# A conditioned LSTM on one core: the first eight recurrent products and four projections on f32 weights, the split of Wh behind them

## The chip, the cores and the metric

The kernel runs on 1 core of one Trainium2 chip. The metric is the device time of one execution in microseconds (us), the median of several runs. TensorE (PE) multiplies, VectorE (DVE) and ScalarE (ACT) do elementwise work, GpSimd (POOL) reduces over partitions, SyncE (SP) issues DMAs.

## The reference

A batch of 32 sequences of 128 steps with 512 features goes through an LSTM of 512 hidden units; the input is added to its output. All tensors are f32. Wx and Wh are 512x2048, 4 MB each.

```python
def reference(x, cond_1024, L0_cond_Wx, L0_cond_Wh, L0_cond_b):
    ...
    xW = jnp.einsum('ntd,dg->ntg', x, Wx) + b
    def step(carry, xw_t):
        prev_h, prev_c = carry
        a = xw_t + prev_h @ Wh
        i = sigmoid(a[:, :H]); f = sigmoid(a[:, H:2*H])
        o = sigmoid(a[:, 2*H:3*H]); g = tanh(a[:, 3*H:])
        next_c = f * prev_c + i * g
        next_h = o * tanh(next_c)
        return ((next_h, next_c), next_h)
    ...
    return x + hs
```

## The kernel before

**Precision.** A value v is written as high + low, two f16 numbers of the value times a power of two. A product takes three matmuls: high x high, high x low, low x high. The powers come from the largest absolute value of each tensor: `weight_top` (DVE) and `weight_sum` (ACT, a bound from a sum) over the columns, a maximum over partitions on POOL, `exponent` and `power_over` on DVE. `weight_hi` (ACT, L299) and `weight_lo` (DVE, L406) write the halves of a weight into `wx_part` and `wh_part`; x is split per chunk of four steps by `x_hi` and `x_lo`, h per step.

**Tiling.** The contraction of 512 is cut into M = 4 parts of 128 partitions. A matmul has 32 columns of the array as its stationary operand (128x32: the 32 batch rows) and streams 512 weight columns; J = 4 of them lie side by side in the array and write the four partition groups of one PSUM bank (128x512: 4 hidden blocks of 32 rows, 4 gates of 128). So a projection (`product`, L644) or a recurrent product (`recurrent`, L654) of one step is 3 x 4 x 4 = 48 matmuls. Four banks hold the gates of four steps; a fifth is for matmuls on zeros (`warm_in`, 4 matmuls each), whose results nobody reads.

**The order on each engine is written by hand;** each engine runs its own list in order and waits on semaphores.

- TensorE, opening: five matmuls that open the banks (`open_bank`), projections of steps 0 to 2 by parts of Wx as its halves are split (144 matmuls), then, after `fix(0)`, the recurrent product of step 0 by parts of Wh (48) with 72 matmuls on zeros in it. Then a loop: projection of step s + 3, recurrent product of step s + 1. The first half of the recurrent product waits for half of `hT`, the second for the other half, the last third for the low part.
- ScalarE in a step (L331): sigmoid of i and f, tanh of g, sigmoid of o, tanh of c in two halves, `seed` (the bias times the scales, written into the bank of step s + 4), in some steps `x_hi`.
- VectorE in a step (L477): `fc`, `ig`, `c` in two halves, then twice the high part of h and its transpose into `hT`, then h itself, its low part and transpose, the output `out_buf`, then one job for later chunks (`x_lo`, `x_scales`, `x_max_of`, `x_turn_of`).
- `fix` (L471): the first three projections are made before Wh's scale is known; `fix(s)` multiplies their bank by `first_ratio` and adds the bias.
- SP's queue: x of chunk 0, Wx in quarters with h0 and x of chunk 1 between them, Wh in quarters with x of chunk 2 after the first, bias, x of chunk 3, residuals; later the output of each chunk, the last chunk in two halves.

In VectorE's opening both weights are done ahead of step 0:

```python
            for m in range(3):
                weight_lo(wh_raw, wh_part, wh_scale, m, wh_hi_ready, wh_lo_ready)
            fix(0)
            power_over(unscale[:, 0:1], i32v(seed_scale[:, 0:1]), 0).then_inc(step_scales_ready, 1)
            weight_lo(wh_raw, wh_part, wh_scale, 3, wh_hi_ready, wh_lo_ready)
            fix(1)
```

## Time and profile before

| | |
|---|---|
| median of 3 runs | 721.06 us (719.53 to 721.78) |
| the profiled execution | 720.11 us, its span 718.3 us |
| TensorE busy | 680.6 us (95%), 12453 matmuls |
| VectorE, ScalarE busy | 514.3 us (72%), 324.1 us (45%) |
| first sigmoid of step 0 | 53.24 us |
| last output ready | 714.93 us |

The profile is one execution; times in it count from the span's start. "Busy" of TensorE includes matmuls that overlap in the array, so the mean duration of one (381 ns) is not the pace at which they follow. A row of a timeline gives start, duration, engine, line, operation, output and inputs, the number merged into the row, and in brackets the idle time before it and what ended it.

### The profile page before, as it was taken

The page shows a single profiled execution, that of the slowest core. Times are in us where ns is not written, and L with a number is a line of the kernel's source. Part 1 is how long each engine was busy: PE and PEld are TensorE (multiplying, and loading weights), DVE is VectorE, ACT ScalarE, POOL GpSimd, SP SyncE. Part 2 cuts the span into 40 slices and gives each one's busy share as a digit, 9 for nine tenths or more (in the row PEclk, how much of TensorE's full clock was granted, in tenths as well). Part 3 has the DMA queues.
Part 4 walks back from the last instruction along what each step waited for, and adds up shares of the span by engine and source line. Part 5 has one row for each costly group of instructions (what it writes and reads, how often), then busy time and mean ns, then how long its engine had stood idle before and what let it go on. Part 6 is the DMA issues. An engine that isn't in the chain of part 4 may idle for free.

```text
span 718.3 us, 30612 instructions
## 1 busy us (share of the span) xinstructions
PE 680.6 (95%) x12453; PEld 326.2 (45%) x12453; DVE 514.3 (72%) x1901; ACT 324.1 (45%) x859; POOL 13.3 (2%) x42
## 2 busy tenths in 40 slices
PE   1659999999999999999999999999999999999996
PEld 0224444444444444444444444444444444444442
DVE  5978777677777777776767777777777776777664
ACT  3854354444444443544444444444443544444442
POOL 1000000000000000000000000000000000000000
PEclk9979999999999999999999999999999999999999
DMA  8800111110111111001111110111111111111100
GB/s 305 269 1 18 44 44 44 44 32 26 30 44 44 44 44 40 24 25 42 44 44 44 44 29 26 33 44 44 44 44 34 27 26 44 44 29 30 29 16 16
DMA packets 57295, 34.09 MB, mean 47 GB/s; under 512 B 6464, under 2 KB 56256, under 8 KB 56256
## 3 DMA queue, kind: packets, MB, share of 16 engines
q1 hardware_dynamic: 57280, 33.91, 16.8%
q8 instruction: 7, 0.11, 0.1%
q14 instruction: 8, 0.07, 0.0%
HBM read 25.49 MB, written 8.39 MB: 47 GB/s over the span
## 4 chain that ended last, share of the span: by engine, by line
PE 93%; ACT 2%; DVE 2%; DMA 1%; SPq 1%; issue 0%; POOL 0%; ACTq 0%; DVEq 0%
PE gates L639 47%; PE gates L632 45%; DMA wx_raw<-in_L_cond_Wx_dram 1%; PE gates L673 1%; ACT wx_part L301 1%; DVE wh_part L409 1%; ACT wh_part L296 1%; SPq L209 0%; SPq L238 0%; SPq L235 0%; DVE wx_max L404 0%; DVE gates L473 0%; DVE x_max L417 0%; DVE bias_first L401 0%; ACT if_act L339 0%
## 5 line engine op out<-in xcount | busy, mean ns | idle before, releaser
L632 PE MATMUL gates<-wx_part,x_part 128*32 128x512 f16 x6144 | 356.2, 381 | 19.7 <-ACT wx_part L301 19.1
L639 PE MATMUL gates<-wh_part,hT 128*32 128x512 f16 x6144 | 355.5, 380 | 10.7 <-DVE gates L473 10.7
L632 PEld LDWEIGHTS gates<-wx_part,x_part 128*32 128x32 f16 x6144 | 165.0, 97 | 189.7 <-issue 22.9
L639 PEld LDWEIGHTS gates<-wh_part,hT 128*32 128x32 f16 x6144 | 155.9, 97 | 188.7 <-DVE hT L504 37.9
L339 ACT ACTIVATE if_act<-gates,unscale 128x256 f32<-128x256 f32 x128 | 60.7, 474 | 340.0 <-PE gates L639 340.0
L484 DVE TENSOR_TENSOR fc<-if_act,c 128x128 f32<-128x128 f32 x128 | 37.4, 292 | 132.2 <-ACT if_act L339 132.2
L500 DVE SCALAR_TENSOR_TENSOR h_part<-tc,h_scale,o_act 128x64 f16<-128x64 f32 x254 | 67.1, 264 | 32.2 <-ACT tc L348 32.2
L328 ACT ACTIVATE gates<-bias_units,seed_scale 128x512 f32<-128x512 f32 x124 | 83.2, 671 | 0.0
L348 ACT ACTIVATE tc<-c 128x64 f32<-128x64 f32 x256 | 59.9, 309 | 30.8 <-DVE c L490 30.8
L504 DVE STREAM_TRANSPOSE hT<-h_part 128x64 f16<-128x64 f16 x254 | 62.3, 245 | 8.7
L343 ACT ACTIVATE o_act<-gates,unscale 128x128 f32<-128x128 f32 x128 | 63.0, 492 | 0.0
L490 DVE TENSOR_TENSOR c<-fc,ig 128x64 f32<-128x64 f32 x256 | 46.4, 223 | 4.4
L511 DVE SCALAR_TENSOR_TENSOR h_part<-h,h_scale,h_part 128x128 f16<-128x128 f32 x127 | 44.7, 352 | 4.5
L341 ACT ACTIVATE g_act<-gates,unscale 128x128 f32<-128x128 f32 x128 | 46.3, 362 | 0.0
L520 DVE TENSOR_TENSOR out_buf<-h,x_res 128x128 f32<-128x128 f32 x128 | 43.2, 338 | 0.0
L515 DVE STREAM_TRANSPOSE hT<-h_part 128x128 f16<-128x128 f16 x127 | 39.5, 311 | 4.4
L486 DVE TENSOR_TENSOR ig<-if_act,g_act 128x128 f32<-128x128 f32 x128 | 37.4, 292 | 0.0
L426 DVE STREAM_TRANSPOSE x_turn<-x_raw 128x512 f32<-128x512 f32 x32 | 35.8, 1119 | 0.0
L316 ACT ACTIVATE x_part<-x_turn,x_scale 128x256 f16<-128x256 f32 x62 | 30.5, 492 | 4.9 <-issue 4.9
L507 DVE TENSOR_TENSOR h<-tc,o_act 128x128 f32<-128x128 f32 x128 | 32.0, 250 | 0.5 <-ACT tc L348 0.5
L457 DVE SCALAR_TENSOR_TENSOR x_part<-x_turn,x_scale,x_part 128x256 f16<-128x256 f32 x62 | 29.2, 472 | 0.0
L267 POOL PARTITION_ALL_REDUCE x_top<-x_max x31 | 10.9, 350 | 611.7 <-DVE x_max L417 611.7
(67 smaller groups left out, 142.1 us busy)
## 6 DMA issues: line engine op xcount, KB each, us to landing
x_raw<-in_x_dram SPq DMA_DIRECT2D x128, 64.0 KB, 2.0
x_res<-in_x_dram SPq DMA_DIRECT2D x128, 64.0 KB, 1.9
out_dram<-out_buf SPq DMA_DIRECT2D x124, 64.0 KB, 1.6
wx_raw<-in_L_cond_Wx_dram SPq DMA_DIRECT2D x4, 1024.0 KB, 7.4
wh_raw<-in_L_cond_Wh_dram SPq DMA_DIRECT2D x4, 1024.0 KB, 14.4
bias_units<-in_L_cond_b_dram SPq DMA_DIRECT2D x4, 64.0 KB, 15.0
out_dram<-out_buf SPq DMA_DIRECT2D x8, 32.0 KB, 1.6
h_in<-in_cond_dram SPq DMA_DIRECT2D x4, 16.0 KB, 4.2
```

The lines of the kernel that those rows point to most:

```text
L328: act.activation(gates[:, s % PB, :], bias_units[:, :], ACT.Copy, scale=seed_scale[:, k % 2:k % 2 + 1]).then_inc(seeded, 1)
L339: act.activation(if_act[:, u, :, :].rearrange("p a c -> p (a c)"), bank[:, 0:2 * P], ACT.Sigmoid, scale=back).then_inc(if_ready, 1)
L341: act.activation(g_act[:, u, :], bank[:, 3 * P:4 * P], ACT.Tanh, scale=back).then_inc(g_ready, 1)
L343: act.activation(o_act[:, u, :].rearrange("p (a x) -> p x a", a=M), bank[:, 2 * P:3 * P].rearrange("p (x a) -> p x a", a=M), ACT.Sigmoid, ...
L348: act.activation(of_blocks(tc[:, u, :], f), of_units(c[:, u, :], f), ACT.Tanh)\
L490: nc.vector.tensor_tensor(out=of_units(c[:, u, :], f), in0=of_units(fc[:, :], f), in1=of_units(ig[:, :], f), op=ALU.add).then_inc(c_ready, 1)
L500: nc.vector.scalar_tensor_tensor(out=h_part[:, HI, mine], in0=tc[:, u, mine], scalar=to_h, in1=o_act[:, u, mine], op0=ALU.mult, op1=ALU.mu ...
L504: nc.vector.transpose(hT[:, 1 - u, HI, MW * f:MW * f + MW, :].rearrange("p m b -> p (m b)"), h_part[:, HI, mine]).then_inc(hT_hi_ready, 1)
L511: nc.vector.scalar_tensor_tensor(out=h_part[:, LO, :], in0=h[:, :], scalar=to_h, in1=h_part[:, HI, :], op0=ALU.mult, op1=ALU.subtract).the ...
L520: nc.vector.tensor_tensor(out=out_buf[:, k % 2, r, :].rearrange("p (x a) -> p x a", a=M), in0=h[:, :].rearrange("p (a x) -> p x a", a=M), ...
L632: last = nc.tensor.matmul(gates[Q * j:Q * j + Q, s % PB, :], x_part[:, a, s % CH, m, :], unit_block(wx_part, b, m, j), start=False, stop=F ...
L639: last = nc.tensor.matmul(gates[Q * j:Q * j + Q, s % PB, :], hT[:, s % 2, a, m, :], unit_block(wh_part, b, m, j), start=False, stop=stop, ...
```

## The change

- **Opening.** The projections of steps 0 to 3 (`x_full`) and the recurrent product of step 0 (`h_full_product`) are matmuls on the f32 weights as loaded and on f32 transposes of x and h (`x_first`, `hT_full`), one matmul in place of three: 64 and 16 of them. They wait for the quarters' DMAs alone, and for four banks that ScalarE seeds with the bias first. Scales of chunk 0 are 1; `fix`, the split of h0 and x of chunk 0 and their scale chains are gone. Wx is still split ahead of step 0, all but the low parts of its last quarter.
- **Steps 0 to 7.** The recurrent products of steps 1 to 7 are 16 f32 matmuls each (`first_recurrent`); no low part of h is made. The largest value of Wh, its scale and its split are spread over the steps: on ScalarE by `step` (sums in steps 0 to 2, two half quarters of high parts in each of steps 3 to 6), on VectorE by `first_jobs` and `wh_pieces`. Step 8 is the first on the split Wh (`first_split`), and from it on all is as before.
- **Queues.** ScalarE issues the DMAs of the first x chunk and of the bias, and two of the four last outputs; SP issues the rest. The last chunk is stored as three steps and one.

`WH_SHARE` is now the part of Wh's third quarter that ScalarE sums. `half(q)` is half q % 2 of quarter q // 2.

```diff
-WH_SHARE = 512
+MAX_SEED_EXP = 60
+WH_SHARE = 1536
...
+                ends = known(i) and chunk_of(i, k) == NCH - 1
+                for a, b in ((0, CH - 1), (CH - 1, CH)) if ends else ((0, CH),):
                     sp.wait_ge(out_ready, CH * chunk_of(i, k) + b)
-                    for j in range(J):
+                    for j in range(J // 2 if ends and b == CH else J):
...
+                if known(i) and now < 2:
+                    weight_sum(wh_raw, wh_part, now, 0, G * H, wh_max[:, now:now + 1], wh_sums_ready)
+                if known(i) and now == 2:
+                    weight_sum(wh_raw, wh_part, now, 0, WH_SHARE, wh_max[:, now:now + 1], wh_sums_ready)
+                if known(i) and 3 <= now < 3 + M:
+                    if now == 3:
+                        act.wait_ge(wh_scale_ready, 1)
+                    for q in (2 * (now - 3), 2 * (now - 3) + 1):
+                        weight_hi(wh_raw, wh_part, wh_scale, q, wh_hi_ready)
+                if r == 1 and not (known(i) and now == 1):
                     x_hi(i, k + 1, 1)
                 if r == 3:
...
-            act.sem_inc(seeded, PB)
+            for j in range(J):
+                act.dma_start(x_raw[Q * j:Q * j + Q, 0, :, :], x_units[0, j, :, :, :])\
+                   .then_inc(x_raw_loaded[0], 16)
+            for j in range(J):
+                act.dma_start(bias_units[Q * j:Q * j + Q, :].rearrange("p (g c) -> p g c", g=G),
+                              bias_rows[j, :, :].partition_broadcast(Q)).then_inc(bias_loaded, 16)
             act.wait_ge(spare_ready, 1)
             act.activation(spare[:, 2:3], spare[:, 0:1], ACT.Sigmoid)
+            act.wait_ge(opened, PB)
+            act.wait_ge(bias_loaded, 16 * J)
+            for s in range(PB):
+                act.activation(gates[:, s, :], bias_units[:, :], ACT.Copy).then_inc(seeded, 1)
             act.wait_ge(wx_in[1], 16)
             weight_sum(wx_raw, wh_part, 1, 0, G * H, wx_max[:, 1:2], wx_sums_ready)
-            first_hi()
             for m, a in ((2, 0), (3, G * H // 2)):
                 act.wait_ge(wx_in[m], 16)
                 weight_sum(wx_raw, wh_part, m, a, G * H, wx_max[:, m:m + 1], wx_sums_ready)
             act.wait_ge(wx_scale_ready, 1)
-            for m in range(M):
-                weight_hi(wx_raw, wx_part, wx_scale, m, wx_hi_ready)
-            for m, a in ((1, 0), (2, 0), (3, WH_SHARE)):
-                act.wait_ge(wh_in[m], 16)
-                weight_sum(wh_raw, wh_part, m, a, G * H, wh_max[:, m:m + 1], wh_sums_ready)
-            act.wait_ge(wh_scale_ready, 1)
-            for m in range(M):
-                weight_hi(wh_raw, wh_part, wh_scale, m, wh_hi_ready)
-            x_hi(0, 1, 0)
+            for q in range(2 * M):
+                weight_hi(wx_raw, wx_part, wx_scale, q, wx_hi_ready)
+                if q == 1:
+                    first_hi()
...
+            act.wait_ge(out_ready, T)
+            for j in range(J // 2, J):
+                act.dma_start(out_units[NCH - 1, j, :, CH - 1:CH, :],
+                              out_buf[Q * j:Q * j + Q, (NCH - 1) % 2, CH - 1:CH, :])\
+                   .then_inc(out_stored[(NCH - 1) % 2], 16)
...
+            def first_jobs(s):
+                if s == 0:
+                    for q in (6, 7):
+                        weight_lo(wx_raw, wx_part, wx_scale, q, wx_hi_ready, wx_lo_ready)
+                if s == 1:
+                    step_scales(0, 1)
+                    x_max_of(0, 2)
+                    x_turn_of(0, 2)
+                    weight_top(wh_raw, 3, 0, HALF, wh_max[:, 3:4])
+                if s == 2:
+                    wh_scale_of()
+                if s == 3:
+                    floor_of()
+                    x_scales(0, 2)
+                    wh_pieces(0)
+                    x_turn_of(0, 3)
+                if s == 4:
+                    x_lo(0, 2, 0)
+                    wh_pieces(1, 2)
+                if s == 5:
+                    step_scales(0, 2)
+                    x_scales(0, 3)
+                    wh_pieces(3, 4)
+                if s == 6:
+                    x_lo(0, 2, 1)
+                    x_max_of(0, 4)
+                    wh_pieces(5, 6)
+                if s == 7:
+                    x_turn_of(0, 4)
 
...
+                    if raw:
+                        nc.vector.scalar_tensor_tensor(
+                            out=h_full[:, mine], in0=tc[:, u, mine], scalar=to_h,
+                            in1=o_act[:, u, mine], op0=ALU.mult, op1=ALU.mult).then_inc(h_hi_ready, 1)
+                        dve.wait_ge(h_hi_ready, PARTS * now + f + 1)
+                        nc.vector.transpose(
+                            hT_full[:, 1 - u, MW * f:MW * f + MW, :].rearrange("p m b -> p (m b)"),
+                            h_full[:, mine]).then_inc(hT_hi_ready, 1)
+                    elif not last:
...
+                if known(i) and now == RAW - 1:
+                    wh_pieces(7)
...
+            nc.vector.transpose(x_first[:, :, :, :],
+                                x_raw[:, 0, :, :].rearrange("p t (x a) -> p t a x", a=M)).then_inc(x_turned, 1)
...
+            for q in range(6):
+                weight_lo(wx_raw, wx_part, wx_scale, q, wx_hi_ready, wx_lo_ready)
+                if q == 1:
+                    first_lo()
...
+            def x_full(s, m):
+                for j in range(J):
+                    last = nc.tensor.matmul(
+                        gates[Q * j:Q * j + Q, s % PB, :], x_first[:, s, m, :],
+                        raw_block(wx_raw, m, j), start=False, stop=False, skip_group_check=True)
+                return last
+            def h_full_product(s, m):
+                for j in range(J):
+                    last = nc.tensor.matmul(
+                        gates[Q * j:Q * j + Q, s % PB, :], hT_full[:, s % 2, m, :],
+                        raw_block(wh_raw, m, j), start=False, stop=m == M - 1, skip_group_check=True)
+                return last
+            def first_recurrent(s):
+                for f in range(PARTS):
+                    pe.wait_ge(hT_hi_ready, PARTS * s + f + 1)
+                    for m in range(MW * f, MW * f + MW):
+                        last = h_full_product(s, m)
+                last.then_inc(gates_done, 1)
...
+            def first_split(s):
+                for f in range(PARTS):
+                    pe.wait_ge(hT_hi_ready, PARTS * s + f + 1)
+                    for m in range(MW * f, MW * f + MW):
+                        pe.wait_ge(wh_hi_ready, 2 * (m + 1))
+                        h_product(s, HI, HI, m)
+                pe.wait_ge(hT_lo_ready, 1)
+                for m in range(M):
+                    h_product(s, LO, HI, m)
+                for m in range(M):
+                    pe.wait_ge(wh_lo_ready, 2 * (m + 1))
+                    last = h_product(s, HI, LO, m, stop=m == M - 1)
+                last.then_inc(gates_done, 1)
 
...
+            pe.wait_ge(seeded, PB)
+            pe.wait_ge(x_turned, 1)
             for m in range(M):
-                pe.wait_ge(wx_hi_ready, pieces_before(m + 1))
-                for s in range(AHEAD):
-                    x_product(s, HI, HI, m)
-                    x_product(s, LO, HI, m)
-                pe.wait_ge(wx_lo_ready, m + 1)
-                for s in range(AHEAD):
-                    last = x_product(s, HI, LO, m)
-            last.then_inc(x_done, AHEAD)
+                pe.wait_ge(wx_in[m], 16)
+                for s in range(CH):
+                    last = x_full(s, m)
+            last.then_inc(x_done, CH)
             pe.wait_ge(hT_hi_ready, PARTS)
-            pe.wait_ge(hT_lo_ready, 1)
-            pe.wait_ge(fixed, 1)
             for m in range(M):
-                for a, b, ready, count in ((HI, HI, wh_hi_ready, pieces_before(m + 1)), (LO, HI, None, 0),
-                                           (HI, LO, wh_lo_ready, m + 1)):
-                    if ready is not None:
-                        pe.wait_ge(ready, count)
-                    last = h_product(0, a, b, m, stop=(m, b) == (M - 1, LO))
-                    if (a, b) == (LO, HI) and m > 0:
-                        warm_in(WARM_START)
+                pe.wait_ge(wh_in[m], 16)
+                last = h_full_product(0, m)
+                if m < M - 1:
+                    warm_in(WARM_START)
             last.then_inc(gates_done, 1)
-            with pe.Fori(0, LOOPS) as i:
+            for s in range(RAW):
+                if s == 0:
+                    warm_in(WARM_END)
+                elif s == 1:
+                    first_product(CH)
+                else:
+                    product(0, s + AHEAD)
+                if s + 1 < RAW:
+                    first_recurrent(s + 1)
+                else:
+                    first_split(RAW)
+            with pe.Fori(RAW // PB, LOOPS) as i:
```

The order on TensorE up to the first loop, before and then after: L632 and L639 before are f16 products with Wx and Wh, L651 and L658 after are the f32 ones, L637 and L644 the f16 ones; L673 and L725 are the matmuls on zeros.

```order
L667 MATMUL gates<-zeros 128x512 x5
L632 MATMUL gates<-wx_part,x_part 32x512 x144
L639 MATMUL gates<-wh_part,hT 32x512 x20
L673 MATMUL gates<-zeros 32x512 x24
L639 MATMUL gates<-wh_part,hT 32x512 x12
```

```order
L719 MATMUL gates<-zeros 128x512 x5
L651 MATMUL gates<-wx_raw,x_first 32x512 x64
L658 MATMUL gates<-wh_raw,hT_full 32x512 x4
L725 MATMUL gates<-zeros 32x512 x24
L658 MATMUL gates<-wh_raw,hT_full 32x512 x4
L725 MATMUL gates<-zeros 32x512 x24
L658 MATMUL gates<-wh_raw,hT_full 32x512 x4
L725 MATMUL gates<-zeros 32x512 x24
L658 MATMUL gates<-wh_raw,hT_full 32x512 x4
L725 MATMUL gates<-zeros 32x512 x44
L658 MATMUL gates<-wh_raw,hT_full 32x512 x16
L637 MATMUL gates<-wx_part,x_part 32x512 x48
```

The 144 + 48 f16 matmuls ahead of the loop became 64 + 16 f32 ones, and each of the next seven recurrent products is 16.

VectorE from the end of its opening into step 0 before, and from the end of its step 3 into step 4 after (L409 and L406 are low parts of weights):

```order
L409 SCALAR_TENSOR_TENSOR wh_part<-wh_raw,wh_scale,wh_part 128x1024 x5
L473 SCALAR_TENSOR_TENSOR gates<-gates,first_ratio,bias_first 128x512
L397 TENSOR_SCALAR unscale<-seed_scale 128x1
L409 SCALAR_TENSOR_TENSOR wh_part<-wh_raw,wh_scale,wh_part 128x1024 x2
L473 SCALAR_TENSOR_TENSOR gates<-gates,first_ratio,bias_first 128x512
```

```order
L557 TENSOR_TENSOR h<-tc,o_act 128x128
L572 TENSOR_TENSOR out_buf<-h,x_res 128x128
L486 TENSOR_SCALAR wh_unscale<-wh_exp 128x1
L487 TENSOR_SCALAR x_floor<-wx_scale,wh_unscale 128x1
L432 TENSOR_SCALAR x_top<-x_top,x_floor 128x1
L391 TENSOR_SCALAR x_exp<-x_top 128x1
L394 TENSOR_SCALAR x_scale<-x_exp 128x1
L398 TENSOR_SCALAR seed_scale<-x_scale,wx_scale 128x1
L406 SCALAR_TENSOR_TENSOR wh_part<-wh_raw,wh_scale,wh_part 128x1024
L422 STREAM_TRANSPOSE x_turn<-x_raw 128x512
L528 TENSOR_TENSOR fc<-if_act,c 128x128
```

The low parts of Wh moved from ahead of step 0 to between the outputs of steps 3 to 7 and the next `fc`.

## Rows read from the trace of the kernel before

**Rows 1.** The page, busy time, share and instructions of TensorE.

```profile
PE 680.6 (95%) x12453; PEld 326.2 (45%) x12453; DVE 514.3 (72%) x1901; ACT 324.1 (45%) x859; POOL 13.3 (2%) x42
```

**Rows 2.** Waits: us in total, times, longest.

```profile
PEld gates L639 <- DVE hT L504: 37.9, 127, 0.5
...
PE gates L632 <- ACT wx_part L301: 19.1, 1, 19.1
...
PE gates L639 <- DVE gates L473: 10.7, 1, 10.7
```

**Rows 3.** Timeline, one step in the middle: start, duration in us.

```profile
341.25 2.76 PE L639 MATMUL gates<-wh_part,hT 128*32 128x512 f16 x48
...
342.70 1.12 DVE L426 STREAM_TRANSPOSE x_turn<-x_raw 128x512 f32<-128x512 f32 x1
...
343.84 2.76 PE L632 MATMUL gates<-wx_part,x_part 128*32 128x512 f16 x48
...
344.66 0.29 DVE L484 TENSOR_TENSOR fc<-if_act,c 128x128 f32<-128x128 f32 x1 [0.85 <-ACT if_act L339]
...
345.83 0.67 ACT L328 ACTIVATE gates<-bias_units,seed_scale 128x512 f32<-128x512 f32 x1
...
346.48 2.77 PE L639 MATMUL gates<-wh_part,hT 128*32 128x512 f16 x48
...
347.08 0.35 DVE L511 SCALAR_TENSOR_TENSOR h_part<-h,h_scale,h_part 128x128 f16<-128x128 f32 x1
347.47 0.31 DVE L515 STREAM_TRANSPOSE hT<-h_part 128x128 f16<-128x128 f16 x1
...
347.70 0.35 DVE L520 TENSOR_TENSOR out_buf<-h,x_res 128x128 f32<-128x128 f32 x1
```

**Rows 4.** Timeline of the opening.

```profile
0.87 1.79 SPq L209 DMA_DIRECT2D x_raw<-in_x_dram  x4
...
17.76 1.22 DVE L404 TENSOR_REDUCE wx_max<-wx_raw 128x1 f32<-128x1024 f32 x1 [0.71 <-DMA wx_raw<-in_L_cond_Wx_dram]
...
20.23 8.61 ACT L301 ACTIVATE wx_part<-wx_raw,wx_scale 128x512 f16<-128x512 f32 x9 [1.32 <-DVE wx_scale L397]
...
22.63 3.68 DVE L409 SCALAR_TENSOR_TENSOR wx_part<-wx_raw,wx_scale,wx_part 128x1024 f16<-128x1024 f32 x3 [0.17 <-ACT wx_part L301]
...
27.39 0.18 PEld L632 LDWEIGHTS gates<-wx_part,x_part 128*32 128x32 f16 x4 [0.24 <-issue]
27.82 2.29 PEld L632 LDWEIGHTS gates<-wx_part,x_part 128*32 128x32 f16 x44 [0.24 <-issue]
...
35.44 8.61 ACT L301 ACTIVATE wh_part<-wh_raw,wh_scale 128x512 f16<-128x512 f32 x9 [1.34 <-DVE wh_scale L397]
...
53.24 0.47 ACT L339 ACTIVATE if_act<-gates,unscale 128x256 f32<-128x256 f32 x1 [3.77 <-PE gates L639]
```

**Rows 5.** The page, DMA issues: KB each, median us from issue to landing.

```profile
bias_units<-in_L_cond_b_dram SPq DMA_DIRECT2D x4, 64.0 KB, 15.0
out_dram<-out_buf SPq DMA_DIRECT2D x8, 32.0 KB, 1.6
h_in<-in_cond_dram SPq DMA_DIRECT2D x4, 16.0 KB, 4.2
```

**Rows 6.** Windows: length, busy per engine (instructions), granted clock, DMA share, GB/s.

```profile
9.00:20.00 11.00, 0.00 (x0) 0.00 (x0) 8.49 (x19) 5.77 (x7) 1.04 (x3) 1.00 1.07 365
...
46.00:48.00 2.00, 2.00 (x24) 0.90 (x20) 1.96 (x4) 0.00 (x0) 0.00 (x0) 0.50 0.00 0
```

**Rows 7.** Instructions by line and form in 0 to 53 us: busy us, mean ns.

```profile
L296 ACT ACTIVATE wh_part<-wh_raw 128x2048 f16<-128x2048 f32 x2 | 3.8, 1895 | 0.0
...
L417 DVE TENSOR_REDUCE x_max<-x_raw 128x1 f32<-128x512 f32 x2 | 1.4, 678 | 0.0
```

**Rows 8.** Timeline of SP at the end.

```profile
714.96 1.73 SPq L226 DMA_DIRECT2D out_dram<-out_buf  x4
```

More of the change, by code:

```diff
@@ L185, in lstm_kernel, with half, raw_block @@
         has_step = lambda i, s: not known(i) or step_of(i, s) < T
-        def weight_pieces(m):
-            w = G * H // 2
-            return ((0, w // 2), (w // 2, w), (w, 2 * w)) if m == 0 else ((0, w), (w, 2 * w))
-        def pieces_before(m):
-            return sum(len(weight_pieces(n)) for n in range(m))
+        HALF = G * H // 2
+        def half(q):
+            return q // 2, HALF * (q % 2), HALF * (q % 2) + HALF
+        def raw_block(raw, m, j):
+            return raw[:, m, :].rearrange("p (g j c) -> p j g c", g=G, j=J)[:, j, :, :]
         def unit_block(part, b, m, j):
@@ L466, in step_scales, with wh_pieces @@
                     dve.wait_ge(x_scale_ready, chunk_of(i, k))
-                    times(h_scale[:, k % 2:k % 2 + 1], seed_scale[:, k % 2:k % 2 + 1], wh_unscale[:, :])
+                    times(h_scale[:, k % 2:k % 2 + 1], seed_scale[:, k % 2:k % 2 + 1],
+                          1.0 if known(i) and chunk_of(i, k) == 1 else wh_unscale[:, :])
                     power_over(unscale[:, k % 2:k % 2 + 1], i32v(seed_scale[:, k % 2:k % 2 + 1]), 0)\
                         .then_inc(step_scales_ready, 1)
-            def fix(s):
-                dve.wait_ge(x_done, max(s + 1, AHEAD))
-                nc.vector.scalar_tensor_tensor(
-                    out=gates[:, s, :], in0=gates[:, s, :], scalar=first_ratio[:, :], in1=bias_first[:, :],
-                    op0=ALU.mult, op1=ALU.add).then_inc(fixed, 1)
+            def wh_pieces(*halves):
+                for q in halves:
+                    weight_lo(wh_raw, wh_part, wh_scale, q, wh_hi_ready, wh_lo_ready)
@@ L480, in step @@
                 last = known(i) and now == T - 1
+                raw = known(i) and now < RAW - 1
                 nxt = (s + 1) // CH % 2
@@ L509, in step @@
                 dve.wait_ge(h_ready, now + 1)
-                if not last:
+                if not raw and not last:
                     nc.vector.scalar_tensor_tensor(out=h_part[:, LO, :], in0=h[:, :], scalar=to_h,
@@ L538, in step @@
-                if r == 3:
-                    x_turn_of(i, k + 3)
+                if known(i) and now < BODY:
+                    first_jobs(now)
+                else:
+                    if r == 0:
+                        x_lo(i, k + 1, 0)
+                    if r == 1:
+                        step_scales(i, k + 1)
+                        x_scales(i, k + 2)
+                    if r == 2:
+                        x_lo(i, k + 1, 1)
+                        x_max_of(i, k + 3)
+                    if r == 3:
+                        x_turn_of(i, k + 3)
@@ L660, in recurrent @@
                             h_product(s, HI, b, m)
[L661 removed]
+                pe.wait_ge(hT_lo_ready, now - RAW + 1)
                 for m in range(M):
@@ L666, in open_bank @@
             def open_bank(n):
-                nc.tensor.matmul(gates[:, n, :], zeros[:, 0:P], zeros[:, :], start=True, stop=False,
+                return nc.tensor.matmul(gates[:, n, :], zeros[:, 0:P], zeros[:, :], start=True, stop=False,
                                  skip_group_check=True)
```

205 lines of the change are left out of this document (70 added, 135 removed).

## The prediction

> **What bounds the kernel now.** The page comes first: TensorE is busy 95% of the span [rows 1]. A busy share does not say whether its work or its waits set the pace; the list of waits does. TensorE waits for the transposed h (`hT`) 127 times, 37.9 us in all, 0.3 us in every step; twice it waits long, 19.1 us for the first split of Wx and 10.7 us for `fix(0)` [rows 2]. So there are two stages: an opening that ends with the gates of step 0, and 127 equal steps.
>
> One step in the middle [rows 3]: 48 recurrent matmuls start at 341.25 and have drained 2.76 later, at 344.01; the next 48 start at 346.48, a step of 5.23 us. Between them TensorE does the 48 projection matmuls of a later step, from 343.84 on. Matmuls of one kind follow each other in (343.84 - 341.25) / 48 = 54 ns; I use 53.4. A step is therefore a loop of 2.76 us of recurrent matmuls (0.2 us of it drain) and 2.47 us of ScalarE and VectorE from their end to the next start. The projection, 2.56 us from 343.84 on, just fits in.
>
> The opening [rows 4]: Wx's last quarter has landed at 17.76; its split runs on ScalarE from 20.23 on, with VectorE behind; then the largest value of Wh is sought, and the split of Wh starts at 35.44 and takes ScalarE 8.61 us. `fix(0)`, behind most of it on VectorE, releases TensorE, which is at 1.2 GHz by then (granted clock 0.50 in 46 to 48 us [rows 6]), and the first sigmoid of step 0 starts at 53.24. TensorE is the victim here: 144 + 48 + 72 matmuls in 50 us.
>
> **What the change does to the opening.** Step 0 and the first four projections need no split and no scale any more, only landed weights. Off the path go both maxima, both splits, the scale chains and `fix`. What is left is a queue on TensorE, if its data are there.
>
> When it can start: the four banks must be seeded with the bias. ScalarE now issues eight DMAs first. Four x issues take SP 1.79 us [rows 4], so eight take 3.7 and end at about 4.5; the table load comes after them and is over before the bias is there. Bias lands 15.0 us after its issue in its old place, behind 8 MB of weights; the nearest row for a new place is `h_in`, four transfers behind one quarter of Wx, 4.2 us [rows 5]. With a queue of its own I take 3 us: landed at 7.3. Four seeds at 0.67 us (the seed of a step [rows 3]) give a start at 10.0, with bounds of 8.5 and 13. Wx is issued 1.8 us earlier than before, so its quarters are no obstacle.
>
> **The unknown price: a matmul on f32 operands.** No row of before shows one. Bound from below: one pass at the f16 rate, 53.4 ns. From above: four column groups of 32 run together now (a group of four takes 4 x 53.4 = 213 ns, one of 512 columns per cycle at 2.4 GHz); if they no longer do, and each needs the four cross products of high and low halves, it is 4 x 213 = 853 ns. I take 4 x 53.4 = 213.6 ns: the kernel's own three f16 products (high x high, high x low, low x high) cost 3 x 53.4, and a full f32 product has the fourth. That is the row nearest in work, and no row shows the column groups to depend on the type. A sentence from the Trainium skill, FP8 and Floating Point Precision, section TensorE Precision Notes: true FP32 takes four passes through the array; the estimate from that is the same 213 ns, and no run here shows it yet.
>
> The opening in units of 53.4 ns: 64 projection matmuls are 256 units. TensorE idles from 3.7 us on, so it starts at 1.2 GHz. Its cold start before lasted from 22.7 to 27.8 us, with groups of four 0.43 us apart until then [rows 4], 12 of them or 48 units in 5.1 us. (That spacing is 512 columns at 1.2 GHz.) The other 208 take 11.1 us: 10.0 + 5.1 + 11.1 = 26.2. Then 16 recurrent f32 matmuls (64 units) and 72 on zeros between them, 136 x 0.0534 = 7.3, and 0.2 to drain: **33.7 us**. Wh's last quarter must be there by 32.6. After Wx's last at about 17 it is 4.2 MB on, at 365 GB/s [rows 6] 11.5 us, so 28.5: not in the way. The split of Wx ends on ScalarE at about 20 + 8.6 + 0.7 = 29, also before step 0. Gain of the opening: 53.2 - 33.7 = **19.5 us**.
>
> **What it does to steps 1 to 7.** Their recurrent product is 16 f32 matmuls, 64 units in place of 48: +0.85 us. No low half of h is made, but that was off the loop. The transposes in the loop are now f32: 128x512 f32 takes 1.12, or 2.2 ns per element, 128x128 f16 0.31 [rows 3]; for the 128x64 half that releases TensorE I take +0.05. A step becomes 5.23 + 0.90 = 6.13 us, and seven cost 7 x 0.90 = **6.3 us**. Step 8 (`first_split`) has 48 f16 matmuls again.
>
> The work that left the opening goes into these steps. VectorE: from `fc` (344.66) to where a raw step ends its output (347.08, where the low half now starts, + 0.35) are 2.77 us; 3.36 of 6.13 are free. The jobs [rows 3, 4, 7]: low parts of half a quarter 1.23, a turn of x 1.1, a maximum 0.68 (512 elements) or 1.22 (1024), small operations 0.15 to 0.2 each, of which a scale chain has four (0.85). Step 0: 2 x 1.23 = 2.5. Step 1: 0.35 + 0.68 + 1.1 + 1.22 = 3.35. Step 2: 1.22 + 0.68 + 0.33 + 0.68 + 0.30 + gaps = 3.4. Step 3: 0.36 + 0.85 + 1.23 + 1.1 = 3.5. Step 4: 0.47 + 2.46 = 2.9. Step 5: 0.35 + 0.85 + 2.46 = 3.7. Step 6: 0.47 + 0.68 + 2.46 = 3.6. Step 7 has a loop of 5.23 behind it, of which 3.39 are taken (344.66 to 347.70 + 0.35): 1.23 + 1.1 = 2.3 against 1.85. What runs over delays the next `fc` and the loop by as much: 0.1 + 0.3 + 0.2 + 0.5 = **1.1 us**.
>
> ScalarE has 2.7 us of its own per step, with the seed. Two halves of high parts are 2.0 (8.61 us for eight halves), a sum over 2048 elements 1.9 + 0.2 [rows 7], an x part 0.5: at most 5.2 of 6.13, so nothing is late; its sum of step 2 ends before VectorE, two maxima later, asks for it. POOL's maximum over partitions lies under `x_max_of`. On SP, bias and the first x are gone from the queue; x of chunk 2, needed in step 1, is issued before 20 us. Every wait that TensorE gains (`wx_hi_ready`, `wh_hi_ready` and their low ones) is for pieces that these sums finish a step ahead, and behind it are queued the matmuls of that step alone.
>
> **The end.** SP issues the last four DMAs from 714.96 on, in 1.73 us [rows 8], and the last lands 1.6 later [rows 5]. With two on SP and two on ScalarE half of the issue goes: **0.9 us**.
>
> Sum: -19.5 + 6.3 + 1.1 - 0.9 = **-13.0 us**. Against the profiled execution, 720.11, this gives 707.1. That execution lies 0.95 below the median of the runs, 721.06, which gives **708.0**.
>
> **The rivals.** (a) *The f32 matmul is dearer than four f16 ones.* On the path are 64 + 16 + 112 = 192 of them, so each further unit of 53.4 ns costs 192 x 0.0534 = 10.3 us. The gain of 13.0 is gone at +68 ns, an f32 matmul of 281 ns; from there on the kernel is slower. If f32 operands halve the rate once more (427 ns) it is 708 + 41 = 749; if the column groups also stop running together (853 ns), 831. For it: the operands have twice the bytes, and no row shows TensorE reading them. Against: its weight loads are busy 45% [rows 1], so that side is not at its edge. Chance 0.15.
>
> (b) *It is cheaper, 107 ns.* Then the opening waits for data: 128 units end at 19.4, and Wh's last quarter at 28.3 sets the end near 28.6, -24.6. The steps cannot follow: VectorE's 2.77 plus 3.2 or so keeps them at 6.0, +5.3, and 0.5 for step 7. -24.6 + 5.8 - 0.9 = -19.7, 701. The Trainium skill, Perfetto Trace Analysis, section Engine Utilization, halves the array's output rate for FP32_LOW_HIGH; taken alone, that is this case. Against it: half the passes would not give a full f32 product. Chance 0.07.
>
> (c) *The steps are crowded.* The jobs wait for each other across engines in ways that my sums miss (the low parts for the high ones, those for the scale, the scale for ScalarE's sum), and VectorE or ScalarE, not TensorE, paces steps 1 to 7, at 7.0 us. That adds 6 us: 714. VectorE has 0.3 us or less to spare in six of eight steps, which speaks for some of it. Still faster. Chance 0.14.
>
> (d) *The opening is not shortened as told:* bias lands 15 us after its issue as before, and TensorE starts at 22: +12 us, 720, no change. Against it: before, 8 MB stood ahead of it in one queue. Chance 0.03.
>
> **How the numbers follow.** My forecast, 703 to 712, has 0.61; (a) 0.15, (b) 0.07, (c) 0.14, (d) 0.03. 0.3%, 2.2 us, is about what a measurement of this kernel can tell from no change. Faster: 0.61 + 0.07 + 0.14 = 0.82; same 0.03; slower 0.15. The range leaves out (a) and spans (b) to (c) with TensorE's start between 8.5 and 13 us (-1.5 to +3): 700 to 717.
>
> **What would show it.** In the profile after: the f32 matmuls at 4 x 53 ns; the first of them at 10 us; the first sigmoid of step 0 near 33.7; then sigmoids 6.1 us apart seven times, then 5.2; VectorE without idle time ahead of `fc` in steps 4, 6, 7 and 8; the last DMA issue 0.9 us after the last output. A pace above 281 ns overturns the sign; sigmoids 7 us apart with TensorE idle in between make it (c).

## The result and the profile after

| | before | changed |
|---|---|---|
| median of 4 runs | 720.63 us | 710.03 us (709.78 to 710.42) |
| ratio, 95% interval | | 0.9857 (0.9845 to 0.9869) |
| span of the profiled execution | 718.3 us | 708.1 us |
| first sigmoid of step 0 | 53.24 | 37.78 |
| first sigmoid of step 8 | 95.16 | 85.93 |
| last sigmoid (step 127) | 712.32 | 702.96 |

The change makes the kernel 1.4% faster (10.6 us); 708.0 us was forecast. The table cuts the 10.2 us of the span into stages: the opening gives 15.5 (53.24 - 37.78), steps 0 to 7 take 6.2 back (48.15 us in place of 41.92), the 119 steps behind them are alike (617.0 and 617.2), and the end gives 0.8 (5.14 us from the last sigmoid to the span's end, 5.98 before).

The timeline of the opening after, against [rows 4]:

```profile
2.68 1.92 ACTq L349 DMA_DIRECT2D bias_units<-in_L_cond_b_dram  x4
...
7.77 1.08 DVE L598 STREAM_TRANSPOSE x_first<-x_raw 128x512 f32<-128x512 f32 x1 [6.63 <-DMA x_raw<-in_x_dram]
...
11.96 2.15 ACT L356 ACTIVATE gates<-bias_units 128x512 f32<-128x512 f32 x4 [5.83 <-DMA bias_units<-in_L_cond_b_dram]
...
14.16 0.20 PEld L651 LDWEIGHTS gates<-wx_raw,x_first 128*32 128x32 f32 x8 [11.42 <-ACT gates L356]
14.16 16.22 PE L651 MATMUL gates<-wx_raw,x_first 128*32 128x512 f32 x128 [10.51 <-ACT gates L356]
15.02 0.20 PEld L651 LDWEIGHTS gates<-wx_raw,x_first 128*32 128x32 f32 x4 [0.66 <-issue]
...
18.43 0.20 PEld L651 LDWEIGHTS gates<-wx_raw,x_first 128*32 128x32 f32 x4 [0.66 <-issue]
...
19.48 0.12 PEld L651 LDWEIGHTS gates<-wx_raw,x_first 128*32 128x32 f32 x4 [0.31 <-issue]
19.91 0.12 PEld L651 LDWEIGHTS gates<-wx_raw,x_first 128*32 128x32 f32 x4 [0.31 <-issue]
...
37.78 0.47 ACT L319 ACTIVATE if_act<-gates,unscale 128x256 f32<-128x256 f32 x1 [8.44 <-PE gates L658]
```

Windows of the same profile (columns as in [rows 6]):

```profile
2.00:4.00 2.00, 1.65 (x4) 0.30 (x2) 0.00 (x0) 0.00 (x0) 0.00 (x0) 1.00 0.94 315
...
10.00:12.00 2.00, 0.00 (x0) 0.00 (x0) 1.30 (x1) 0.04 (x1) 0.00 (x0) 1.00 1.18 290
...
14.00:18.00 4.00, 3.84 (x20) 0.99 (x24) 0.97 (x1) 4.00 (x6) 0.00 (x0) 1.00 1.02 424
```

Read it in three parts. First, TensorE's first f32 matmul waits 10.5 us for the seeds. The seeds wait for the bias, which is issued from 2.68 on and is used at 11.96. Second, the price that before could not show: the 64 f32 matmuls of the projections are 128 records, two passes each, and a pass of four lies 19.91 - 19.48 = 0.43 us from the next, so an f32 matmul costs 2 x 0.43 / 4 = 0.214 us, four f16 ones. Third, from 14.16 to 18.43 the passes are 0.85 us apart, twice the later 0.43. That is the pace of 1.2 GHz against 2.4. It is read from the spacing alone: the granted clock of 14 to 18 us stands at 1.00, as it does from 22 to 28 us in the kernel before, where the f16 groups were 0.43 us apart too.

The steps: a timeline of the changed kernel from the recurrent product of step 3 to the start of step 4's, against [rows 3].

```profile
52.16 0.16 PEld L658 LDWEIGHTS gates<-wh_raw,hT_full 128*32 128x32 f32 x8 [0.30 <-DVE hT_full L546]
52.18 3.63 PE L658 MATMUL gates<-wh_raw,hT_full 128*32 128x512 f32 x32
...
55.88 0.47 ACT L319 ACTIVATE if_act<-gates,unscale 128x256 f32<-128x256 f32 x1 [2.17 <-PE gates L658]
...
56.38 0.29 DVE L528 TENSOR_TENSOR fc<-if_act,c 128x128 f32<-128x128 f32 x1 [0.26 <-ACT if_act L319]
...
57.97 0.25 DVE L546 STREAM_TRANSPOSE hT_full<-h_full 128x64 f32<-128x64 f32 x1
...
58.26 0.16 PEld L658 LDWEIGHTS gates<-wh_raw,hT_full 128*32 128x32 f32 x8 [0.36 <-DVE hT_full L546]
```

The product is 3.63 us long (2.76 before), and the way round through ScalarE and VectorE takes 2.45 us, as before. VectorE has 0.26 us idle ahead of this `fc`, where it had 0.85; ahead of the `fc` of steps 1 to 8 it has 0.84, 0.34, 0.26, 0, 0.45, 0, 0 and 0. The sigmoids of steps 0 to 8 are 6.03, 6.03, 6.04, 6.10, 6.09, 6.03, 6.03 and 5.80 us apart.

The end, against [rows 8]: the last output is ready at 705.57 and two queues issue two DMAs each, one of them

```profile
705.61 0.86 ACTq L377 DMA_DIRECT2D out_dram<-out_buf  x2
```

### The profile page after: what moved, and what is told of

The parts are those of the page before. It is cut to its first block, busy times and chain, and to the rows that moved or that the text cites. A ratio compares the mean times of both kernels' runs of the same rounds, so it can differ in the third digit from the quotient of the medians.

```text
span 708.1 us, 30375 instructions
## 1 busy us (share of the span) xinstructions
PE 690.7 (98%) x12305; PEld 323.6 (46%) x12305; DVE 502.5 (71%) x1864; ACT 325.0 (46%) x859; POOL 13.5 (2%) x40
## 4 chain that ended last, share of the span: by engine, by line
PE 95%; DVE 2%; DMA 1%; ACT 1%; ACTq 0%; issue 0%; DVEq 0%
PE gates L637 44%; PE gates L644 44%; PE gates L658 3%; PE gates L651 2%; PE gates L725 2%; DMA bias_units<-in_L_cond_b_dram 1%; DVE wh_part L406 1%; ACT gates L356 0%; ACTq L346 0%; ACT tc L328 0%; ACTq L349 0%; DVE out_buf L572 0%; DVE ig L530 0%; DVE fc L528 0%; DVE hT_full L546 0%
## 5 line engine op out<-in xcount | busy, mean ns | idle before, releaser
L637 PE MATMUL gates<-wx_part,x_part 128*32 128x512 f16 x5952 | 342.7, 379 | 0.0
L644 PE MATMUL gates<-wh_part,hT 128*32 128x512 f16 x5760 | 332.0, 379 | 0.3 <-DVE hT L565 0.3
L637 PEld LDWEIGHTS gates<-wx_part,x_part 128*32 128x32 f16 x5952 | 160.1, 97 | 164.0 <-issue 4.3
L644 PEld LDWEIGHTS gates<-wh_part,hT 128*32 128x32 f16 x5760 | 145.8, 97 | 166.7 <-DVE hT L554 35.7
L550 DVE SCALAR_TENSOR_TENSOR h_part<-tc,h_scale,o_act 128x64 f16<-128x64 f32 x240 | 63.4, 264 | 30.2 <-ACT tc L328 30.2
L554 DVE STREAM_TRANSPOSE hT<-h_part 128x64 f16<-128x64 f16 x240 | 58.8, 245 | 8.3
L321 ACT ACTIVATE g_act<-gates,unscale 128x128 f32<-128x128 f32 x128 | 46.3, 362 | 0.0
L561 DVE SCALAR_TENSOR_TENSOR h_part<-h,h_scale,h_part 128x128 f16<-128x128 f32 x120 | 42.3, 352 | 4.3
L565 DVE STREAM_TRANSPOSE hT<-h_part 128x128 f16<-128x128 f16 x120 | 37.4, 312 | 4.1
L658 PE MATMUL gates<-wh_raw,hT_full 128*32 128x512 f32 x256 | 29.5, 594 | 0.0
```

The source lines that it names most:

```text
L321: act.activation(g_act[:, u, :], bank[:, 3 * P:4 * P], ACT.Tanh, scale=back).then_inc(g_ready, 1)
L550: nc.vector.scalar_tensor_tensor(out=h_part[:, HI, mine], in0=tc[:, u, mine], scalar=to_h, in1=o_act[:, u, mine], op0=ALU.mult, op1=ALU.mu ...
L554: nc.vector.transpose(hT[:, 1 - u, HI, MW * f:MW * f + MW, :].rearrange("p m b -> p (m b)"), h_part[:, HI, mine]).then_inc(hT_hi_ready, 1)
L637: last = nc.tensor.matmul(gates[Q * j:Q * j + Q, s % PB, :], x_part[:, a, s % CH, m, :], unit_block(wx_part, b, m, j), start=False, stop=F ...
L644: last = nc.tensor.matmul(gates[Q * j:Q * j + Q, s % PB, :], hT[:, s % 2, a, m, :], unit_block(wh_part, b, m, j), start=False, stop=stop, ...
L658: last = nc.tensor.matmul(gates[Q * j:Q * j + Q, s % PB, :], hT_full[:, s % 2, m, :], raw_block(wh_raw, m, j), start=False, stop=m == M - ...
```

## The experiments

Each kernel is the changed one with the edit shown; `...` marks lines left out. Times are medians of four runs, where nothing else is said. A ratio is to the kernel before, measured beside it. The first four kernels were measured together, without the changed kernel, so they are set against the two measurements of it: 710.03 us (ratio 0.9857), and 709.34 us (0.9834) further down. These two ratios already differ by 0.2%, so differences of less are read from the profiles alone, and a profile is one execution.

**Bias alone on ScalarE's queue.** This asks why TensorE starts late.

```diff
+            load_x(0, 0)
             for m in range(M):
                 sp.dma_start(wx_raw[:, m, :], wx_rows[m, :, :]).then_inc(wx_in[m], 16)
...
-            for j in range(J):
-                act.dma_start(x_raw[Q * j:Q * j + Q, 0, :, :], x_units[0, j, :, :, :])\
-                   .then_inc(x_raw_loaded[0], 16)
```

> The changed kernel with the first x chunk back on SP's queue ahead of Wx, so that bias alone is on ScalarE's and is issued from 0.7 us on in place of 2.7. Theory (the start of TensorE waits for bias, which lands at 11.9 because x and four 1 MB-class transfers share the same 16 DMA engines with it): bias lands near 6, the seeds end near 8.5, and the first f32 matmul then waits for Wx's first quarter (issued at 2.7 again) at about 9.5; it starts 4.5 us earlier than 14.16, total about 705.5. Rival (a 64 KB broadcast of bias is slow by itself, whatever shares the engines): bias lands near 10 to 11 at best, gain 1 to 2 us, total about 708.5.

Measured: 704.37 us, ratio 0.9788 (0.9771 to 0.9804). The timeline of its opening:

```profile
5.16 2.15 ACT L354 ACTIVATE gates<-bias_units 128x512 f32<-128x512 f32 x4 [1.05 <-DMA bias_units<-in_L_cond_b_dram]
5.27 1.09 DVE L596 STREAM_TRANSPOSE x_first<-x_raw 128x512 f32<-128x512 f32 x1 [4.12 <-DMA x_raw<-in_x_dram]
...
8.26 4.50 PE L649 MATMUL gates<-wx_raw,x_first 128*32 128x512 f32 x20 [4.61 <-DMA wx_raw<-in_L_cond_Wx_dram]
```

The DMA issues of the bias on the two pages, of the changed kernel and then of this one:

```profile
bias_units<-in_L_cond_b_dram ACTq DMA_DIRECT2D x4, 64.0 KB, 7.0
...
bias_units<-in_L_cond_b_dram ACTq DMA_DIRECT2D x4, 64.0 KB, 2.6
```

Bias is there at 5.1 in place of 11.9. Of these 6.8 us 2.0 are the earlier issue (0.73 in place of 2.68), and most of the rest is the shorter time from issue to landing, 2.6 us in place of 7.0. What is late next is Wx's first quarter, at 8.26, and the first sigmoid comes at 32.35, 5.4 us earlier. The rival, a broadcast slow by itself, is out: it was slow because of what was issued ahead of it and beside it, with a DMA share of 0.94 to 1.18 from 2 us on. The edit does two things at once, though. It takes x from ahead of the bias in its queue, and it delays Wx's first quarter on SP from 0.87 to 2.71. How much each is worth was not measured.

**No zeros between the matmuls of step 0.**

```diff
-WARM_START = 6
+WARM_START = 0
```

> The changed kernel without the 72 matmuls on zeros between the recurrent matmuls of step 0. Theory (Wh has landed long before, so they are pure cost on the chain): they are 72 x 53.4 ns = 3.8 us, step 0's first sigmoid comes at 33.9 in place of 37.78, total about 706.2, TensorE at 2.4 GHz throughout. Rival (TensorE runs ahead of the landing of Wh or of the split of Wx, so that it waits as long as the zeros took): gain below 1 us, total about 709.5.

Measured: 705.78 us, ratio 0.9814 (0.9797 to 0.983); first sigmoid at 32.27, with no wait for Wh. TensorE started 0.7 us earlier in this profile (13.47), the zeros are 3.9, and the rest is the 0.9 by which the cold start was shorter. The 1.6 us of earlier start and shorter cold start are not the edit's: nothing in it acts ahead of them, and this profile is of the fastest of the four runs (704.69). With the late start these 72 matmuls were cost.

**Zeros ahead of the seeds.**

```diff
+            warm_in(34)
             pe.wait_ge(seeded, PB)
```

> The changed kernel with 136 matmuls on zeros in the fifth bank while TensorE waits for the seeds. Theory (the first 4.9 us of f32 matmuls run at 1.2 GHz because TensorE idled for 10.5 us): the first f32 matmuls start at 14.2 at once 0.43 us per group and pass instead of 0.86; 4.9 us become 2.5, total about 707.7. Rival (matmuls on zeros or the pause at the semaphore do not keep the clock, or they end late and push the start): total 710 or more.

Measured: 707.42 us, ratio 0.9832 (0.9816 to 0.9849). Its rows of weight loads show the full pace, 0.43 to 0.45 us from pass to pass, from the first f32 pass on:

```profile
13.61 0.16 PEld L651 LDWEIGHTS gates<-wx_raw,x_first 128*32 128x32 f32 x8 [1.17 <-ACT gates L356]
14.06 0.13 PEld L651 LDWEIGHTS gates<-wx_raw,x_first 128*32 128x32 f32 x4 [0.30 <-issue]
```

The 128 passes take 13.94 us, 16.22 in the changed kernel: the cold start costs 2.3 us there, as expected. It is not the same in every execution: the same passes take 15.28 us in the profile of the experiment before this one and 16.71 in that of the first. Matmuls on zeros in the wait remove it, so its cause is that TensorE stood idle.

**Three quarters of the f32 product in steps 1 to 7.** This asks what paces these steps.

```diff
                 for f in range(PARTS):
                     pe.wait_ge(hT_hi_ready, PARTS * s + f + 1)
-                    for m in range(MW * f, MW * f + MW):
-                        last = h_full_product(s, m)
+                    for m in range(MW * f, min(MW * f + MW, M - 1)):
+                        last = h_full_product(s, m, stop=m == M - 2)
```

> The changed kernel with 12 of the 16 f32 matmuls in the recurrent products of steps 1 to 7 (the last quarter of the contraction is left out, so h is not the reference's there). TensorE's part of a step is then as long as with 48 f16 matmuls. Theory by the sums of the prediction (VectorE's jobs fill a step of 6 us almost wholly): VectorE takes over as what paces steps 1 to 3 and 5 to 7, and the eight steps from 37.78 shrink only from 48.2 to about 46.3 us, total about 708.1. Rival (f32 matmuls alone pace these steps, jobs lie in slack): seven steps shrink by 0.85 us each, 48.2 to 42.3, total about 704.

Measured: 706.79 us, ratio 0.9827 (0.9809 to 0.9845). The first sigmoids of steps 0 and 8:

```profile
36.64 0.47 ACT L319 ACTIVATE if_act<-gates,unscale 128x256 f32<-128x256 f32 x1 [8.09 <-PE gates L658]
...
82.37 0.47 ACT L319 ACTIVATE if_act<-gates,unscale 128x256 f32<-128x256 f32 x1 [3.01 <-PE gates L644]
```

45.7 us for eight steps, where 46.3 was expected and the rival said 42.3. VectorE has no idle time ahead of `fc` in any of them; from `fc` to `fc` they take 5.17 (step 0), 5.62, 5.61, 6.18, 5.40, 5.98, 6.03 and 5.73 us (steps 1 to 7). In steps 2 to 7 `fc` starts 0.3 to 1.0 us later than the sigmoid ahead of it would allow, so there VectorE's jobs set the pace. They hold steps 1 to 6 within 0.7 us of the 6.03 of the f32 matmuls, and a quarter less of the product gained 2.4 us where TensorE alone offered 5.9. (The total is also lower by 1.1 us of earlier first sigmoid.)

**The changed kernel again, two combinations, and its end undone.** These four were measured together.

> The changed kernel itself, on the chip and in the rounds of the three that follow, so that they are compared with it there. All theories expect the ratio to the kernel before of the first measurement, 0.986.

The edit of the first experiment (bias alone), and

```diff
-WARM_START = 6
+WARM_START = 0
```

> The changed kernel with bias alone on ScalarE's queue and without the 72 matmuls on zeros between the recurrent matmuls of step 0. Alone these gave 5.4 and 5.5 us at step 0's first sigmoid (32.35 and 32.27 in place of 37.78). If both gains add, TensorE is done at 8.3 + 16.1 + 3.4 + 0.2 = 28.0. Theory (the next thing that is late is ScalarE, which has eight halves of Wx's high parts to write from about 20.3 on, until 29.3, ahead of its first sigmoid): first sigmoid at 29.3, total about 3 us below the kernel with bias alone on its queue. Rival (Wh's last quarter lands later than 28 and sets the end): first sigmoid wherever a wait of TensorE for a Wh quarter ends. Second rival (they add in full): 28.0.

On top of these two edits:

```diff
+            warm_in(11)
             pe.wait_ge(seeded, PB)
```

> The last kernel with 44 matmuls on zeros ahead of the seeds as well, so that the f32 matmuls start at 2.4 GHz. By TensorE alone its product of step 0 would be done at 8.3 + 13.7 + 3.4 + 0.2 = 25.6. Theory (ScalarE's high parts of Wx are the bound): no gain over the last kernel, first sigmoid at 29.3 again. Rival (TensorE is still the bound): 2.4 us less.

```diff
-                for a, b in ((0, CH - 1), (CH - 1, CH)) if ends else ((0, CH),):
+                for a, b in ((0, CH // 2), (CH // 2, CH)) if ends else ((0, CH),):
                     sp.wait_ge(out_ready, CH * chunk_of(i, k) + b)
-                    for j in range(J // 2 if ends and b == CH else J):
+                    for j in range(J):
...
-            act.wait_ge(out_ready, T)
-            for j in range(J // 2, J):
...
```

> The changed kernel with its end undone: all last outputs are issued by SP, the last chunk in two halves as in the kernel before. Theory: the last four DMA issues take 1.7 us in a row again in place of 0.9, total 0.8 to 0.9 us more than the changed kernel. Rival (the landing of the last DMA and the end of the program hide the issue): no difference.

| kernel | us | ratio | interval |
|---|---|---|---|
| changed again | 709.34 | 0.9834 | 0.9814 to 0.9854 |
| bias and no zeros | 706.19 | 0.9786 | 0.9756 to 0.9817 |
| these and 44 zeros ahead | 706.75 | 0.9795 | 0.9771 to 0.982 |
| end undone | 710.62 | 0.9854 | 0.9833 to 0.9876 |

The changed kernel again has 0.9834, where 0.986 was expected; the two intervals overlap. The gains do not add, and not for the reason I gave. The weight loads and the windows of the kernel with bias alone and no zeros (columns as in [rows 6]):

```profile
27.16 0.13 PEld L656 LDWEIGHTS gates<-wh_raw,hT_full 128*32 128x32 f32 x4 [0.22 <-issue]
31.35 0.16 PEld L656 LDWEIGHTS gates<-wh_raw,hT_full 128*32 128x32 f32 x8 [4.06 <-DMA wh_raw<-in_L_cond_Wh_dram]
...
33.30 0.19 PEld L723 LDWEIGHTS gates<-zeros 128*32 128x32 f16 x4 [0.24 <-issue]
33.73 0.19 PEld L723 LDWEIGHTS gates<-zeros 128*32 128x32 f16 x4 [0.24 <-issue]
```

```profile
32.00:34.00 2.00, 2.00 (x20) 0.76 (x16) 0.33 (x2) 0.83 (x3) 0.00 (x0) 0.50 0.27 73
34.00:36.00 2.00, 2.00 (x32) 0.97 (x28) 1.65 (x8) 1.76 (x5) 0.00 (x0) 0.75 0.00 1
```

TensorE is done with all that has landed and waits for Wh's last quarter; that is the first rival. The weight loads stand still for 4.06 us, the matmuls for 3.2. ScalarE, which I had named, is only just behind this bound: it finishes Wx's high parts at 30.78, later than the 29.3 I expected, and the quarter is used at 31.35. After the wait the granted clock is 0.50 and groups of four are 0.43 us apart, so step 0 to step 1 takes 6.83 us (33.16 to 39.99) in place of 6.03. With the 44 zeros as well the wait is 4.29 and that step 7.75 us. With bias alone and the zeros left in, step 1's first sigmoid came at 38.39, 1.6 us earlier: here the zeros between the matmuls are free, and worth the clock. The end undone: the span is 708.9 against 708.0, and SP's last four issues take 1.73 us again. Behind the last sigmoid the span has 5.98 us in place of 5.12, so the 0.9 us are there, though the intervals of the two ratios overlap.

**Wh's landing, and how many zeros.** These three were measured together, and all have the edit of the first experiment (bias alone). The first also has `WARM_START = 0` and

```diff
+            sp.wait_ge(wh_in[M - 1], 16)
+            load_residual(0, 0)
             sp.wait_ge(x_turned, 1)
             load_x(0, 2)
             sp.wait_ge(x_turned, 2)
             load_x(0, 3)
-            load_residual(0, 0)
             load_residual(0, 1)
```

> Bias alone on ScalarE's queue and no matmuls on zeros between those of step 0 (the kernel that waited 4.1 us for Wh's last quarter, landed at 31.3, and had its first sigmoid at 33.16), with SP's later transfers (residual, x of chunks 2 and 3) issued only once Wh has landed. Theory (the landing of Wh is late because those 64 KB transfers share the engines with it from 26 us on, where the share is over 1.0 and the rate falls to 180 to 280 GB/s): Wh's last quarter lands at 28 to 29 and the first sigmoid comes at 29.5; the residual is there in time or costs up to 1 us. Rival (each engine works its queue in order, and Wh's last packets are as late whatever stands behind them): landing at 31 again, and 1 us or more lost on the late residual and x.

The second has `WARM_START = 3`:

> Bias alone on ScalarE's queue, with half of the matmuls on zeros (36 of 72). Theory (with all of them TensorE reaches Wh's last quarter at 31.4, just when it has landed, so they cost nothing, and their use is to keep TensorE at 2.4 GHz while it waits): first sigmoid between 31 and 32.4, total within 1 us of the kernel with all zeros, 704.4, and no 1.2 GHz stretch, since the wait is 1 to 2 us. Rival (the zeros are cost): 1.9 us less.

The third has `warm_in(11)` ahead of the wait for the seeds:

> Bias alone on ScalarE's queue, all 72 matmuls on zeros, and 44 more ahead of the seeds so that the f32 matmuls start at 2.4 GHz. By TensorE's queue alone the product of step 0 ends at 8.3 + 13.7 + 7.3 = 29.5. Theory (Wh's last quarter, landed at 30 to 31.3, is the bound): first sigmoid at 31 to 32.3, the gain over the kernel with bias alone on its queue is under 1.2 us. Rival (TensorE is the bound): first sigmoid at 29.7, 2.4 us less.

| kernel, all with bias alone | us | ratio, interval | matmuls wait for Wh | first sigmoid |
|---|---|---|---|---|
| Wh alone, no zeros | 703.59 | 0.9778 (0.9753 to 0.9803) | three times, up to 1.4 us, until 30.46 | 31.59 |
| 36 zeros | 704.48 | 0.9792 (0.9766 to 0.9818) | 2.4 us, until 31.20 | 32.33 |
| 72 zeros and 44 ahead | 705.31 | 0.9803 (0.9773 to 0.9834) | 0.5 us, until 30.66 | 31.80 |

All three wait for Wh, and the intervals of the three ratios overlap with each other and with that of bias alone (704.37 us, 0.9788). For the last two this is what the theories said: TensorE is no longer the bound. For the first, Wh's last quarter still lands at 30.4, though nothing is queued behind it and the DMA share is 0.13 in 28 to 30 us: not the 28 to 29 expected. It is 0.2 to 0.7 ahead of the other two in these profiles, and the total does not tell them apart. That later transfers delay it is thus neither shown nor excluded. Against the 31.35 of the same kernel without this edit it gained at most 0.9 us, so the greater part of the lateness behind the forecast 28.5 has another cause, which stays open. In this kernel ScalarE finishes Wx's high parts at 31.02, 0.6 us before the first sigmoid, so it is close to being the bound as well.

**VectorE's jobs of step 7.**

```diff
                 if s == 5:
...
-                    wh_pieces(3, 4)
+                    wh_pieces(5)
                 if s == 6:
...
-                    wh_pieces(5, 6)
+                    wh_pieces(6, 7)
...
-                if known(i) and now == RAW - 1:
-                    wh_pieces(7)
...
-                    pe.wait_ge(wh_lo_ready, 2 * (m + 1))
+                    pe.wait_ge(wh_lo_ready, (2, 3, 4, 6)[m])
```

> The changed kernel with VectorE's jobs lightened: two of the eight low parts of Wh are left out (so the recurrent product is not the reference's from step 8 on), the others are written in steps 3 to 6, and none stands ahead of step 7's output. Theory (the eighth step is 0.57 us over 5.23 because VectorE's jobs, 2.3 us after step 7's chain, delay its fc): sigmoid to sigmoid it becomes 5.2 to 5.3, the other steps stay at 6.03 since f32 matmuls pace them; from the first sigmoid to that of step 8 47.5 us in place of 48.15. Rival (first_split's waits for the weights' pieces on TensorE make it long): 5.8 again.

A single run: 709.43 us, and the theory falls. The sigmoids of steps 7 and 8 are at 79.32 and 85.12, 5.80 apart again, with VectorE idle for 1.32 us ahead of the last `fc`. The timeline of this kernel shows why:

```profile
81.72 1.06 PE L642 MATMUL gates<-wh_part,hT 128*32 128x512 f16 x16
...
82.71 0.31 DVE L565 STREAM_TRANSPOSE hT<-h_part 128x128 f16<-128x128 f16 x1
...
83.07 1.91 PE L642 MATMUL gates<-wh_part,hT 128*32 128x512 f16 x32 [0.29 <-DVE hT L565]
```

`first_split` puts 16 matmuls (0.85 us) ahead of those that need the low part of h, where `recurrent` puts 32 (1.7 us), and the low part is transposed only 1.3 us after TensorE starts. TensorE starts the 32 others at 83.07, 1.35 after the first 16 and 0.5 late. In the changed kernel these two starts are 82.53 and 83.89, as far apart, and its step is 5.80 us where the kernel before has 5.31. The rival had the engine right but not the wait: TensorE waits for the low part of h, not for the weights' pieces. (Some of the high x low matmuls moved ahead of low x high might fill that gap; it was not tried.)

## Why the prediction was right, and where its terms were off

- **Bound and stages**: right. The middle steps are the same; all of the difference is in the opening, eight steps and the end.
- **Price of an f32 matmul** (213.6 ns between 53.4 and 853): measured 214. The rivals (a), with its turning point at 281 ns, and (b) are out. (Rival (b) takes 28.3 for the landing that the opening puts at 28.5; nothing hangs on it.) The Trainium skill (Perfetto Trace Analysis, section Engine Utilization) halves the array's output rate for FP32_LOW_HIGH. The trace agrees for each recorded pass (0.43 us for a group of four, twice the f16 time), but there are two passes per matmul, so the price is four and not two. The Trainium skill (FP8 and Floating Point Precision, section TensorE Precision Notes) counts four passes through the array for true FP32. The measured price is those four, though the trace records two.
- **Start of TensorE**: the term that was mis-sized. "With a queue of its own I take 3 us: landed at 7.3", start at 10.0, bounds 8.5 and 13. It landed at 11.9 and the start was 14.16, past the upper bound. Bias is not on a queue of its own but behind x on ScalarE's, and both share the engines with Wx, which SP now issues at 0.87. The 3 us stood on no row: the nearest one had 4.2, and even that gives a start at 11.2. First in its queue it takes 2.6 us, as the first experiment shows. The opening gave 15.5 us in place of 19.5 for this alone: from TensorE's start to the first sigmoid are 23.6 us, 23.7 in the sum. Rival (d), the bias 15 us behind its issue, was too much in size (about 7 us), but its mechanism, transfers in the way of the bias, is what cost the 4 us.
- **Cold start** (5.1 us at half pace, then 11.1, together 16.2): measured 16.22. That it fits to 0.1 us is luck, as the same passes take 15.28 and 16.71 us in other profiles.
- **Wh's last quarter** ("28.5: not in the way"): right for this kernel, where it is needed at 36.7, but the 28.5 was too early. In the experiments it lands at 30.5 to 31.6 and is the next bound.
- **Steps 1 to 7** (+6.3 for f32, +1.1 for VectorE's jobs, together 7.4): measured 6.2. A step is 6.03 us, 0.80 over the one step of 5.23 that the prediction read, and 0.84 over the 5.19 that the 127 steps before take on average. So the +0.85 for the matmuls is about right, and the 0.05 for the transposes is not there (128x64: 0.24 us in f32, 0.24 in f16). VectorE has no idle time ahead of the `fc` of steps 4, 6, 7 and 8, just as forecast, but of the 1.1 us of overrun almost nothing reaches the loop: only `fc` of step 4 is late, by 0.18 us, and that step takes 6.09. The 0.5 that I put on VectorE in step 7 has the size of what is there (5.80 - 5.23 = 0.57) but the wrong cause: it is TensorE's order in `first_split`. That the size fits is luck.
- **Rival (c)**, steps of 7.0 us, is out: none is above 6.10. The kernel with 12 of 16 matmuls shows how near VectorE is.
- **The end**: 0.8 to 0.9 us, as forecast, and shown by undoing it.
- **The sum** in the terms measured: -15.5 + 6.2 - 0.1 - 0.8 = -10.2 us of span, where -13.0 was forecast. Two errors of opposite sign make up most of the 2.8 between, 4.0 in the opening and -1.2 in the steps. That the total falls inside 703 to 712 is in part luck: with the start alone wrong it would have been 712, at the edge.

## What to carry to other kernels

A tensor that is small but gates the first instruction of the bound engine should be first in its queue. A second queue did not make it quick here, where the DMA share was 0.94 or more. Moving four DMA issues brought the ratio from 0.9834 to 0.9857 down to 0.9788, half as much again as the change itself. Count the passes on unsplit operands against the wait for a split. Four units in place of three paid in the opening, where waits of 19.1 and 10.7 us for splits and scales went away and one of 10.5 us for the bias came. In the steps, where such a wait had not been on the path, they cost 0.85 us each. And when an item leaves the path, look for the landing behind it: five more combinations of edits, with 2 to 6 us less on TensorE ahead of step 0, gave nothing beyond bias alone that could be measured.

## What the runs showed that I had not expected

- A transfer's time depends on what is issued beside it more than on its size: bias, 4 x 64 KB, took 15.0 us behind both weights, 7.0 behind x and beside Wx, 2.6 in front of its queue with x beside it.
- An f32 matmul appears as two records with a weight load each, every pass at half the f16 rate (0.43 us for a group of four), and four column groups run together in it as in f16.
- Matmuls on zeros can be cost or use in the same place. With TensorE late they cost 3.9 us. With TensorE early, a wait in their place (the weight loads 4.06 us, the matmuls 3.2) was followed by a granted clock of 0.50; waits of the matmuls of 2.4 us with half of the zeros, and of three times up to 1.4 us with none, were followed by 1.00.
